# Two-layer block on eight cores: norms of two Q or K products made together, the r mix behind the keys, tile preparation beside Q

## The diff under test

The norm matmuls of an even-numbered Q or K product are no longer made on their own; they are kept until those of the next product and then issued with them, four matmuls in a row into the four 32-row parts of `p_n`. This applies to groups 0 to 6; the last group, which is made one product at a time beside the next stage (`solo`), keeps two at a time. The r mix of group G+1 is scheduled after the keys of G+1 instead of before them, its pieces 1.7 instead of 2.3 us of modelled time apart. The `prep1` of the tiles of group G+2 is deferred from each Q product instead of each V product, by 0.6 instead of 1.0. The k mix of group G+2 starts behind the second K product instead of the last Q product.

```diff
         def norms():
-            B.PE.wait(res["t"])
-            if solo:
-                B.PE.wait(te)
-            elif p % 2 == 0:
-                B.PE.wait(self.pn_free)
+            self.squares.append((res["t"], k2))
+            if not solo and p % 2 == 0:
+                return
             p_n = bank[:, 0:512] if solo else B.p_n[:]
-            for h in range(2):
-                o4 = (p % 2) * 2 + h
-                ins = nc.tensor.matmul(p_n[32 * o4: 32 * o4 + 32, :], B.ones[:, 0:32], sq[:, h * TG:(h + 1) * TG],
-                                       start=True, stop=True, tile_position=(0, 32 * o4))
+            B.PE.wait(te if solo else self.pn_free)
+            made, self.squares = self.squares, []
+            for t_sq, _ in made:
+                B.PE.wait(t_sq)
+            o4 = (p % 2) * 2 if solo else 0
+            for _, kk in made:
+                for h in range(2):
+                    ins = nc.tensor.matmul(p_n[32 * o4: 32 * o4 + 32, :], B.ones[:, 0:32],
+                                           self.t2[kk][:, h * TG:(h + 1) * TG],
+                                           start=True, stop=True, tile_position=(0, 32 * o4))
+                    o4 += 1
             tn = B.PE.inc(ins)
-            self.t2_free[k2] = [tn]
+            for _, kk in made:
+                self.t2_free[kk] = [tn]
@@ run
             if G < 7:
-                self.mix(G + 1, "r", 2.3)
                 for p in range(4):
                     self.keys(G + 1, p)
+                self.mix(G + 1, "r", 1.7)
...
             for ti in range(4):
                 self.v_tile(G, ti)
-                if G < 6:
-                    B.after(1.0, lambda G=G, ti=ti: self.prep1(G + 2, ti))
...
             for p in range(4):
                 self.qk(G, True, p)
-                if p == 3 and G < 6:
+                if G < 6:
+                    B.after(0.6, lambda G=G, p=p: self.prep1(G + 2, p))
+            for p in range(4):
+                self.qk(G, False, p)
+                if p == 1 and G < 6:
                     B.until(self.tr1, 4 * G + 11)
                     self.mix(G + 2, "k", 2.2)
-            for p in range(4):
-                self.qk(G, False, p)
```

More of the change, by code:

```diff
@@ L677, in __init__ @@
         self.kh_free = None
+        self.squares = []
         self.qk_red = {}
@@ L916, in qk @@
         k1, k2 = self.t2_take(), self.t2_take()
+        assert not {k1, k2} & {kk for _, kk in self.squares}
         q, sq = self.t2[k1], self.t2[k2]
@@ L964, in norms @@
                 self.pair_free[2] = [te, tr]
-            elif p % 2 == 1:
+            else:
                 B.DVE.wait(tn)
```

## What the kernel has to compute

```python
# sublayer 2 (channel mix); x_prev is x moved by one token
xr = mu_r * x + (1.0 - mu_r) * x_prev
xk = mu_k * x + (1.0 - mu_k) * x_prev
r = sigmoid(xr @ W_r.T)
k_act = square(relu(xk @ W_k.T))
out = r * (k_act @ W_v.T)
# sublayer 3 (16 heads of 64): its projections are made in the same stage
Q, K, V = X @ Wq, X @ Wk, X @ Wv
attn = softmax(Q K^T / 8)
```

## Baseline

| What | Value |
|---|---|
| median of three runs | 3331.06 us (3330.82 to 3332.09) |
| the profiled execution: span of its slowest core | 3332.5 us |
| spans of the 8 cores | 3320.1 to 3332.5 us |
| PE busy | 3087.7 us, 93% |
| DVE busy | 1565.9 us, 47% |
| ACT busy | 1853.7 us, 56% |
| POOL busy | 668.8 us, 20% |
| share of PE in the chain that ended last | 73% |

### Its profile

How to read it: one execution, slowest core, us unless ns; L and a number is a source line. 1 busy time by engine, 2 the same in 40 slices (tenths; PEclk the granted TensorE clock), 3 DMA queues, 4 the chain that set the end, 5 groups by cost and what they waited for, 6 DMA issues and landing times.

```text
span 3332.5 us, 54668 instructions; the slowest of 8 cores (3320.1 to 3332.5 us)
## 1 busy us (share of the span) xinstructions
PE 3087.7 (93%) x19462; PEld 1214.9 (36%) x19462; DVE 1565.9 (47%) x2808; ACT 1853.7 (56%) x1948; POOL 668.8 (20%) x1157
## 2 busy tenths in 40 slices
PE   6899997999999998779999999999999999999988
PEld 3444443444444432213333333333333333333333
DVE  3455576655665533343444344344354354354332
ACT  2344433333333337876676676776776776776521
POOL 1244435322233220020030030030030030030111
PEclk9899998999999999979999999999999999999999
DMA  7344648343454431664444344344344353253242
GB/s 165 111 144 138 171 108 192 99 120 106 116 133 111 105 106 63 140 148 139 134 121 137 123 124 138 119 136 133 112 146 128 113 157 126 98 163 118 78 146 93
DMA packets 226906, 421.44 MB, mean 126 GB/s; under 512 B 84048, under 2 KB 108624, under 8 KB 225488
## 3 DMA queue, kind: packets, MB, share of 16 engines
q1 hardware_dynamic: 213936, 378.10, 35.9%
q0 software_dynamic: 12704, 39.85, 7.8%
HBM read 357.06 MB, written 104.86 MB: 139 GB/s over the span
## 4 chain that ended last, share of the span: by engine, by line
PE 73%; DVE 8%; ACT 7%; issue 5%; DMA 4%; POOL 2%; SPq 1%; DVEq 0%; ACTq 0%; POOLq 0%
PE ps L1379 11%; PE ps L1391 10%; PE ps L767 9%; PE ps L1427 8%; PE p_t L1196 7%; PE ps L760 6%; PE ps L1178 6%; ACT c_pt L95 4%; PE p_n L1203 4%; PE ps L523 3%; PE ps L366 2%; PE ps L1322 2%; PE p_n L464 2%; DMA c_v<-s_v 1%; DMA r_xa<-s_x 1%
## 5 line engine op out<-in xcount | busy, mean ns | idle before, releaser
L95 ACT ACTIVATE c_pt<-ps,negm 128x1024 bf16<-128x1024 f32 x1024 | 1075.1, 1115 | 225.8 <-PE ps L1180 224.4
L1178 PE MATMUL ps<-c_q,c_k 64*128 64x512 bf16 x1024 | 330.4, 386 | 94.9 <-ACT c_pt L95 79.2
L1379 PE MATMUL ps<-c_h,c_wg 128*128 128x512 bf16 x1536 | 367.5, 382 | 14.1 <-DMA c_h<-c_h 14.1
L1391 PE MATMUL ps<-c_h,c_wu 128*128 128x512 bf16 x1536 | 365.5, 381 | 0.0
L1427 PE MATMUL ps<-c_wd,c_hh 128*128 128x512 bf16 x1536 | 353.0, 383 | 6.8 <-DVE c_o L1328 4.6
L1180 PE MATMUL ps<-c_q,c_k 64*128 64x512 bf16 x1024 | 332.7, 388 | 0.0
L1196 PE MATMUL p_t<-c_pt,c_v 128*64 128x512 bf16 x2048 | 323.2, 396 | 2.2 <-DVE c_pvs L1214 1.9
L1385 DVE SCALAR_TENSOR_TENSOR c_th<-c_th,ps 128x512 f32<-128x512 f32 x192 | 132.1, 688 | 391.9 <-ACT c_th L95 391.9
L151 POOL TENSOR_SCALAR c_pof<-c_pof 128x1 f32<-128x1 f32 x32 | 6.6, 206 | 1358.4 <-DVE c_pof L144 1358.4
L95 ACT ACTIVATE c_th<-ps 128x512 f32<-128x512 f32 x192 | 114.7, 597 | 280.5 <-PE ps L1379 264.0
L1397 DVE TENSOR_TENSOR c_hh<-c_th,ps 128x512 bf16<-128x512 f32 x192 | 130.9, 682 | 211.7 <-PE ps L1391 207.2
(11 more groups left out here) (208 smaller groups left out, 4366.0 us busy)
## 6 DMA issues: line engine op xcount, KB each, us to landing
c_wg<-s_wg SPq DMA_DIRECT2D x192, 256.0 KB, 2.8
c_wu<-s_wu SPq DMA_DIRECT2D x192, 256.0 KB, 3.1
s_x<-r_xt SPq DMA_DIRECT2D x64, 512.0 KB, 3.9
c_k<-s_k SPq DMA_DIRECT2D x64, 512.0 KB, 4.6
c_v<-s_v SPq DMA_DIRECT2D x64, 512.0 KB, 5.5
r_xa<-x SPq DMA_DIRECT2D x32, 512.0 KB, 5.4
r_xt<-x SPq DMA_DIRECT2D x32, 512.0 KB, 4.0
r_xa<-s_x SPq DMA_DIRECT2D x32, 512.0 KB, 5.0
```

The lines of the kernel that those rows point to most:

```text
L95: return self.ACT.inc(self.nc.scalar.activation(*a, **k))
L1178: nc.tensor.matmul(bank[:, 0:512], k_[0:64, tc * 128:(tc + 1) * 128], q_[0:64, :], start=True, stop=True, tile_position=(0, 0))
L1379: ins = nc.tensor.matmul(pA, self.wg[j][:, dc * 128:(dc + 1) * 128], self.h3[:, dc * TG:(dc + 1) * TG], start=(dc == 0), stop=(dc == DC - 1))
L1391: ins = nc.tensor.matmul(pB, self.wu[j][:, dc * 128:(dc + 1) * 128], self.h3[:, dc * TG:(dc + 1) * TG], start=(dc == 0), stop=(dc == DC - 1))
```

## Expected

TensorE was taken to bound the changed stage. The r mix's 16 us, the norms' 7 us, and preparation's 4 us gained and 4 us lost sum to 23 us off 3331 us: 3308 us, range 3295 to 3326.

## Timing with the edit

The kernel now needs 1.4% less time.

The changed kernel takes 3284.62 us (median) against 3331.36 us for the kernel before on the same chip: ratio 0.986, 95% interval 0.9846 to 0.9874, 46.7 us less. Some executions, here one of the four of the changed kernel, were slower at a lower granted clock on one die or both; the medians are of all executions, the ratios and intervals of the others alone.

A forecast was written before the change was run, and what follows sets the result against it.

The forecast's parts named there:

- all three gains: In the changed stage: r mix behind the keys 16 us, norms together 7 us, preparing beside Q 4 us gained.
- I count 2.3 us for each of seven groups: 16 us: Transposes before the V products: with the r mix behind the keys the chain comes 2.3 us earlier per group, 16 us.
- 28 x 0.25 = 7 us: Norm matmuls of Q and K: a second pair is nearly free, 4 pairs in each of 7 groups, 7 us.
- 4 us gained and 4 us lost: Preparing beside Q: 4 us gained without the r mix there, 4 us lost to k mix in the next group's tiles.
- It ends slower if the prepared tiles beside Q meet the square and copy work.: Beside Q: a new 3 us wait for each of 24 tiles gives 3380 us, half of them 3344; slower 0.08.

## Looking back

### Why the prediction was too small

It forecast 3308 us, 23 us faster, with 3295 as the lower end; the kernel took 3284.62 us, 47 us faster. The direction and the parts named were right; the sizes of all three gains were too small, and for the largest the work that was counted was not the work that held TensorE up.

The main cause of the measured outcome is the place of the r mix: with the mix alone put back before the keys, and its pieces 2.3 us apart again, the kernel took 3316.72 us, 32 us more than with the whole change. The parts are not independent. The norms made together in the kernel before gave 16 us (3316.09 us); with the mix moved too, but the preparation still beside V, the kernel took 3291.48 us, 25 us less; with the preparation moved as well 7 us less again. So the mix is worth 25 us without the moved preparation and 32 with it.

**"I count 2.3 us for each of seven groups: 16 us" for the r mix.** This is the term that failed most. Before the V products of seven groups TensorE waits up to 3.4 us for a transpose, and the gain from moving the mix away was sized by the r-mix pieces between the last tile's statistics and the copy out of the transpose bank, because the profile ends these seven waits with such a piece. But the program does not let a transpose wait for a mix piece: it waits for the scaled tile `r_h` and for the copy out of the bank. In group 1 before, the copy ended at 652.88 us, the scaled tile at 653.75, and the transpose started at 654.00; the piece that the row names ended at 653.82 and was only the last VectorE instruction to end before it:

```profile
652.20 0.68 DVE L217 COPY b_h<-p_t 128x1024 bf16<-128x1024 bf16 x1
652.51 1.24 ACT L95 ACTIVATE r_h<-r_xt,b_pre 128x1024 bf16<-128x1024 f32 x1 [4.19 <-POOL b_pre L160]
...
653.40 0.42 DVE L743 TENSOR_TENSOR b_d<-b_hx 128x512 bf16<-128x512 bf16 x1
```

Followed along the chain of group 3 (start times in us from the first key product, before and after, on one and the same core): the second norm's residual add on GpSimd 9.00 and 7.08 us, the tile's statistics on VectorE 13.36 and 9.88, its scaling on ScalarE 16.96 and 13.48, the transpose 18.43 and 14.95. So the transpose came 3.48 us earlier, not 2.3, and from the statistics to the transpose it takes 5.07 us in both: the pieces that were counted cost nothing, and those ahead of the statistics cost all of it. That the mix was the right thing to move was in part luck. With the mix alone put back the add and the transpose stand at 9.00 and 18.45 us again; summed over seven groups the time from the first key product to the first V product fell by the change from 131.3 to 110.0 us on the median core. Two things add up. The mix pieces had delayed earlier links as well (the add by 1.9 us); and in the timeline of the kernel before one piece takes four times its usual time beside GpSimd's add, and the statistics stand behind this piece and the next in VectorE's program (all six pieces `b_xr` that start during such an add between 500 and 1190 us take 2.89 or 2.90 us):

```profile
643.05 0.75 DVE L745 SCALAR_TENSOR_TENSOR b_xr<-b_d,b_mu,b_hx 128x512 bf16<-128x512 bf16 x1
...
644.91 2.34 POOL L857 TENSOR_TENSOR r_xt<-r_xt,r_o 128x1024 f32<-128x1024 f32 x1
644.92 2.89 DVE L745 SCALAR_TENSOR_TENSOR b_xr<-b_d,b_mu,b_hx 128x512 bf16<-128x512 bf16 x1
...
648.92 0.69 DVE L141 BATCH_NORM_STATS2 b_pre<-r_xt 128x6 f32<-128x512 f32 x1
```

The Trainium skill, page "SBUF — State Buffer", section "Who interferes with whom", says that a VectorE instruction with two inputs in SBUF contends with a GpSimd instruction that reads SBUF, and that the port pair they share is an exclusive lock; the trace agrees with 2.89 against 0.75 us beside an add of 2.34 us. In the changed kernel this still happens, but a square of the keys meets the add (2.60 instead of 0.68 us), and with no mix pieces queued around it the statistics start 0.5 us after the add ends.

**Waits counted by their length alone.** The sum took a wait for the idle time that the profile prints. TensorE then works at 0.50 of its clock for some microseconds: the V products after a 3.01 us wait took 15.17 us instead of 13.98. With eleven useless matmuls put into that wait, in the kernel before, the V products came back to 13.98 us and the kernel became 8 us faster. In the stage the change took the time at less than the full clock from 51.2 to 22.1 us on the median core. Weighed by the share of the clock that was missing, 0.50 or 0.19, this is 20.5 and 10.0 us; the 10.5 us between them are the most that the clock can have given, if TensorE had work all the time. The Trainium skill, page "TensorE: Matmul & The Clock Gate", section "HAM oscillation — how this bites in real kernels", counts a throttled stretch in the same way, as half its time lost, on top of the wait; the run with the useless matmuls bears this out: its time lost, so counted, fell by 10.3 us, and the kernel by 8.

**"28 x 0.25 = 7 us" for the norms.** The mechanism was right, the price of a pair wrong. The 0.32 us between the printed starts of a pair and of the next product is not what the pair costs, because matmul ends are modelled and consecutive matmuls overlap. From the start of one K product to the next is 3.88 us with a pair of norms between and 3.45 us between two products without one, as these lines of TensorE's timeline before show; the pair cost 0.43 us:

```profile
694.64 3.63 PE L760 MATMUL ps<-b_h,b_wk 128*128 128x512 bf16 x16
698.20 0.39 PE L954 MATMUL p_n<-b_vs,ones 128*32 128x512 bf16 x2
698.52 3.63 PE L760 MATMUL ps<-b_h,b_wk 128*128 128x512 bf16 x16
...
713.64 3.62 PE L767 MATMUL ps<-b_fr,b_xr 128*128 128x512 bf16 x16
717.09 3.62 PE L767 MATMUL ps<-b_fv,b_ka 128*128 128x512 bf16 x16
```

After, four of them stand between two products, and the distance is the same, 3.88 us from 683.05 to 686.93:

```profile
683.05 3.62 PE L768 MATMUL ps<-b_fr,b_xr 128*128 128x512 bf16 x15
686.59 0.39 PE L959 MATMUL p_n<-b_t,ones 128*32 128x512 bf16 x2
686.60 0.39 PE L959 MATMUL p_n<-b_vs,ones 128*32 128x512 bf16 x2
686.93 3.63 PE L768 MATMUL ps<-b_fv,b_ka 128*128 128x512 bf16 x16
```

28 x 0.43 = 12 us; the norms alone made the kernel before 16 us faster (11 to 21). The rest, if it is real, is not in shorter waits of the transposes, which came to 20.8 and 19.7 us in the profiled core against 19.9 and 19.8 before; the time lost to a low clock in the stage fell by 3.4 us, from 20.5 to 17.1. Why it fell was not tried.

**"4 us gained and 4 us lost" for preparation and k mix.** The moved preparation was put at nothing in all. Undoing it and the k mix together cost 7 us (3291.48 us), the smallest of the three parts. The loss in the next group's first tiles hardly came: r and kv products of most groups take 28.30 us before and 28.51 after, and the 0.21 us came with the norms, since the norms alone in the kernel before also gave 28.51. Only in group 4 is it 30.10 after against 28.99, with 1.2 us of waiting for VectorE in the matmul of the bound. The gain lies in the first group. There VectorE's program held the statistics of a tile whose load had not landed, in front of a copy out of the transpose bank, and TensorE waited for the copy. From the timeline before:

```profile
574.92 0.69 DVE L141 BATCH_NORM_STATS2 b_pre<-r_xa 128x6 f32<-128x512 f32 x1 [11.49 <-DMA r_xa<-s_x]
...
576.44 0.66 DVE L217 COPY b_hx<-p_t 128x1024 bf16<-128x1024 bf16 x1
...
577.25 1.01 PE L209 MATMUL p_t<-ident,r_h 128*128 128x128 bf16 x8 [10.79 <-DVE b_hx L217]
```

Preparing later leaves the load more time: VectorE's waits for these loads fall from 24.2 us in all to 6.0, and are 18.0 with the preparation put back alone. In the first group Q and K together take 37.4 us after and 44.8 with the preparation put back. The prediction read this row as a wait for VectorE's copies, where it was a wait for a load passed on through VectorE's order.

**"It ends slower if the prepared tiles beside Q meet the square and copy work."** It happened in small: in each of groups 0 to 5 a transpose beside K waits once (15.3 us over six waits, with half clock behind five of them), and Q and K of groups 1 to 5 take 169.8 us together against 159.6 with the preparation put back beside V. This took back most of what the first group gained: in the stage of the profiled executions the median core shows 1.7 us from the moved preparation.

### What to carry to other kernels

Work that nobody waits for soon, such as the mix of the next group, still sets the time if it stands in an in-order engine's program ahead of a chain that somebody does wait for: place it behind the chain, and follow the chain through all its links to size the gain. Count an idle stretch of TensorE with the granted clock behind it, in the windows view, and price short matmuls by the distance between the products on either side, not by the printed gaps. Where a row names an instruction as what ended a wait, look in the program whether the engine waits for that one at all: here the mix piece was only the last to end. Then look at what stands in front of the one it does wait for, in its engine's program; here it was once a DMA.

### What was unexpected of the hardware

Idle stretches of 1.9 to 3.6 us in front of a transpose were enough to bring the granted clock down to 0.50: in the changed kernel the K products behind such a wait, 2.77 us in these lines of TensorE's timeline, took 4.81 us in place of 3.62.

```profile
669.81 1.01 PE L209 MATMUL p_t<-ident,r_h 128*128 128x128 bf16 x8 [2.77 <-DVE b_hx L217]
670.61 4.81 PE L761 MATMUL ps<-b_h,b_wk 128*128 128x512 bf16 x15
```

The clock did not fall behind every wait of that length: behind one of 2.87 us, at 578.6 us of the same trace, it stayed at 1.00. What decides it was not tried. And adding 2.4 us of useless matmuls to each of six waits made a kernel 8 us faster.
